# First rounds of a batched scan kernel: weight maxima by a matmul, ranks and scatters in pairs of groups, conv input in other memory, bias on VectorE

## What was changed

In the prologue and the second round the maximum of each weight over partitions is taken by a matmul of ones with a diagonal of the maxima, into PSUM, and a reduction on VectorE; the GpSimd reductions are gone. The arithmetic on mob is split, and its first part comes ahead of the norm statistics. Ranks are in the order of groups (both heads of one group, then the next), and after each pair of groups their indices are cast; each scatter of round 0 waits for its own pair. xs lies in the memory of u. The dt/B/C bias is added by VectorE when it moves that block out of PSUM. The splits of the second and third weight stand at other places of the second round.

```diff
...
-xs = rows[:, 0:2 * (N + 2)].rearrange("p (a n) -> p a n", a=2)
...
-dbc = dsum[:, :, :].rearrange("p h n -> p (h n)")[:, 0:G * NH * NDBC].rearrange("p (g r) -> p g r", g=G)
...
-u = sb("u", [P, KT, HALF])
+u_xs = sb("u_xs", [P, 2 * (N + 2)])
+u = u_xs[:, 0:KT * HALF].rearrange("p (k n) -> p k n", k=KT)
+xs = u_xs[:, :].rearrange("p (a n) -> p a n", a=2)
...
+ones = sb("ones", [P, P])
+w_diag = gt[:, 1, 0:3 * P].rearrange("p (w m) -> p w m", w=3)
+PAIRS = G // 2
@@ SyncE @@
     def fin(a0, a, b, c):
         if isinstance(b, int) and b == 0:
-            sp.wait_ge(s_idx, 1)
+            sp.wait_ge(s_idx, PAIRS)
@@ TensorE @@
     def prologue():
...
+        weight_everywhere(0)
...
     def split_xn(cols):
...
+    def weight_everywhere(w):
+        pe.wait_ge(s_ones, 1)
+        pe.wait_ge(s_wdg, w + 1)
+        nc.tensor.matmul(b_ps[1][:, (w + 1) * P:(w + 2) * P], ones[:, :], w_diag[:, w, :], start=True, stop=True).then_inc(s_wall, 1)
...
+            if isinstance(b, int) and b == 0:
+                weight_everywhere(1)
+                weight_everywhere(2)
...
+        if isinstance(b, int) and hb == 0 and step == 2:
+            pe.wait_ge(s_war, 3)
@@ ScalarE @@
     def prologue():
...
         for part in range(2 * KT):
...
-        act.wait_ge(p_ready, P_NORM + 1)
-        nc.scalar.activation(score_row, p_ps[0:NH * G, 0:P], ACT.Copy).then_inc(p_out, 1)
+            if part == 3:
+                act.wait_ge(p_ready, P_NORM + 1)
+                nc.scalar.activation(score_row, p_ps[0:NH * G, 0:P], ACT.Copy).then_inc(p_out, 1)
...
             if a is not None and m < KT:
...
-                if m == 0:
-                    after(act, s_scat, a * SCAT)
...
-            if isinstance(b, int) and hb == 1:
-                split_weights(1)
...
+            if isinstance(b, int) and hb == 0:
+                split_weights(1)
         elif step == 3:
...
-            if isinstance(b, int) and hb == 1:
+            if isinstance(b, int) and hb == 0:
                 split_weights(2)
...
         if a is not None:
+            after(act, s_scat, a * SCAT)
@@ VectorE @@
-    def token_scores():
-        dve.wait_ge(s_cst, 16)
+    def mobius_norms():
+        dve.wait_ge(s_small, SMALL * 16)
...
+    def token_parts():
+        dve.wait_ge(s_cst, 16)
...
+    def token_scores():
...
-    RANKS_AT = ((0, 2), (2, 6), (6, 8), (8, 8), (8, 8), (8, NH * G))
     def token_ranks(first, last):
...
-        for hg in range(first, last):
-            h, g = hg // G, hg % G
+        for gh in range(first, last):
+            h, g = gh % NH, gh // NH
...
-    def token_rows():
-        step(V.tensor_tensor(cnt[:, 0, :, :], cnt[:, 0, :, :], cnt[:, 1, :, :], ALU.add))
-        step(V.tensor_tensor(cnt[:, 0, :, :], cnt[:, 0, :, :], cnt[:, 2, :, :], ALU.add))
-        step(V.tensor_scalar(cnt[:, 0, 1, :], cnt[:, 0, 1, :], float(ZROWS), None, ALU.add))
-        V.tensor_copy(idx_c[:, :], cnt[:, 0, :, :].rearrange("p h g -> p (h g)"))
-        V.tensor_copy(idx_a[:, :], cnt[:, 0, :, :].rearrange("p h g -> p (h g)")).then_inc(s_idx, 1)
+            if gh % (2 * NH) == 2 * NH - 1:
+                token_rows(g // 2)
+    def token_rows(pair):
+        gs = slice(2 * pair, 2 * pair + 2)
+        step(V.tensor_tensor(cnt[:, 0, :, gs], cnt[:, 0, :, gs], cnt[:, 1, :, gs], ALU.add))
+        step(V.tensor_tensor(cnt[:, 0, :, gs], cnt[:, 0, :, gs], cnt[:, 2, :, gs], ALU.add))
+        step(V.tensor_scalar(cnt[:, 0, 1, gs], cnt[:, 0, 1, gs], float(ZROWS), None, ALU.add))
+        V.tensor_copy(idx_c[:, :].rearrange("p (h g) -> p h g", h=NH)[:, :, gs], cnt[:, 0, :, gs])
+        V.tensor_copy(idx_a[:, :].rearrange("p (h g) -> p h g", h=NH)[:, :, gs], cnt[:, 0, :, gs]).then_inc(s_idx, 1)
...
     def weight_abs(w):
...
+    def weight_diag(w):
+        dve.wait_ge(s_cst, 16)
+        dve.wait_ge(s_wmax, w + 1)
+        V.tensor_scalar(w_diag[:, w, :], ident, w_max[:, w:w + 1], None, ALU.mult).then_inc(s_wdg, 1)
     def weight_scale(w):
...
+        dve.wait_ge(s_wall, 3 if w else 1)
+        V.tensor_reduce(w_in[:, w:w + 1], b_ps[1][:, (w + 1) * P:(w + 2) * P], AX.X, ALU.max).then_inc(s_war, 1)
...
         if a is not None:
-            after(dve, s_scat, a * SCAT)
+            after(dve, a_ready, a * A_USES)
...
-            after(dve, a_ready, a * A_USES)
...
-        if isinstance(a, int) and a == 0:
-            token_ranks(*RANKS_AT[0])
...
             if isinstance(a, int) and a == 0:
-                token_ranks(*RANKS_AT[m + 1])
+                token_ranks(m, m + 1)
...
     def scan_step(b, h, step):
...
         if step == 0:
+            if isinstance(b, int) and hb == 0:
+                for w in (1, 2):
+                    weight_abs(w)
+                    weight_diag(w)
+            if isinstance(b, int) and hb == 1:
+                split_weights(1)
...
-            if isinstance(b, int) and hb == 1:
-                weight_abs(2)
+            if isinstance(b, int) and hb == 0:
+                weight_scale(1)
                 weight_scale(2)
...
-            if isinstance(b, int) and hb == 0:
-                weight_abs(1)
-                weight_scale(1)
...
     def copy_dbc(a):
-        after(dve, s_row, a * G)
+        after(dve, s_scat, a * SCAT)
...
-        V.tensor_copy(dbc.rearrange("p (q g) r -> p g q r", q=NN),
-                      a_ps[A_DBC % A_BANKS][:, :].rearrange("p (g q r) -> p g q r", q=NN, r=P // 2)[:, :, :, 0:NH * NDBC]
-                      ).then_inc(a_out[A_DBC % A_BANKS], 1)
+        part = a_ps[A_DBC % A_BANKS][:, :].rearrange("p (g q r) -> p g q r", q=NN, r=P // 2)
+        bias = dbc_b[:, :].rearrange("p (h r) -> p h r", h=NH).unsqueeze(1).broadcast_to((P, G // NN, NH, NDBC))
+        for q in range(NN):
+            ins = V.tensor_tensor(xtok[:, q * (G // NN):(q + 1) * (G // NN), :, DH:ROW],
+                                  part[:, :, q, 0:NH * NDBC].rearrange("p g (h r) -> p g h r", h=NH), bias, ALU.add)
+            ins.then_inc(s_row, 1) if q == 0 else ins.then_inc(a_out[A_DBC % A_BANKS], 1)
...
         if isinstance(a, int) and a == 0:
-            token_ranks(*RANKS_AT[-1])
-            token_rows()
+            token_ranks(KT, 2 * KT)
         if isinstance(b, int) and b == 0:
-            split_weights(1)
...
                 if a0 is not None and n == 0:
...
+                if isinstance(a, int) and a == 0 and n == 0:
+                    token_ranks(2 * KT + 2 * m, 2 * KT + 2 * m + 2)
...
     def prologue():
+        mobius_norms()
         for kt in range(KT):
...
+        weight_diag(0)
...
+        weight_scale(0)
...
-        weight_scale(0)
+        token_parts()
...
+        token_scores()
...
-        token_scores()
@@ GpSimd @@
 def _(pool):
+    nc.gpsimd.memset(ones[:, :], 1.0).then_inc(s_ones, 1)
...
-    def weight_max(w):
-        pool.wait_ge(s_wmax, w + 1)
-        nc.gpsimd.partition_all_reduce(w_in[:, w:w + 1], w_max[:, w:w + 1], P, bass.bass_isa.ReduceOp.max).then_inc(s_war, 1)
     def prologue():
...
-        weight_max(0)
-        norm_scale(0, None)
...
+        norm_scale(0, None)
...
-            if isinstance(b, int) and hb == 1:
-                weight_max(2)
         elif step == 1:
...
-        elif step == 3 and isinstance(b, int) and hb == 0:
-            weight_max(1)
...
     def scatter(a, g):
-        pool.wait_ge(*a_done(a, A_DBC))
-        nc.gpsimd.tensor_tensor(xtok[:, g, :, DH:ROW], dbc[:, g, :].rearrange("p (h r) -> p h r", h=NH),
-                                dbc_b[:, :].rearrange("p (h r) -> p h r", h=NH), ALU.add).then_inc(s_row, 1)
-        pool.wait_ge(s_row, a * G + g + 1)
+        if isinstance(a, int) and a == 0:
+            pool.wait_ge(s_idx, g // 2 + 1)
+        if g < G // NN:
+            pool.wait_ge(s_row, a + 1)
+        else:
+            pool.wait_ge(*a_done(a, A_DBC))
...
         if a is not None:
-            if isinstance(a, int) and a == 0:
-                pool.wait_ge(s_idx, 1)
-            else:
+            if not (isinstance(a, int) and a == 0):
...
```

More of the change, by code:

```diff
@@ L248, in build @@
         s_wmax = sem("s_wmax")
+        s_ones = sem("s_ones")
+        s_wdg = sem("s_wdg")
+        s_wall = sem("s_wall")
         s_war = sem("s_war")
```

## The computation

```python
x = x + L0(_gn(x), ...)            # x: (8, 512, 32, 32), group norm over 32 groups
x = x + einsum('oi,nihw->nohw', L1_weight, _gn(x)) + L1_bias

def L0(x):                         # heads 2, states 8, N = 1024 tokens
    xz = silu(einsum('oc,bchw->bohw', in_proj_w, x) + in_proj_b)
    x_ssm, res, gate = split(xz, 3, axis=1)
    xf = silu(conv1d_depthwise3(x_ssm, dw_w) + dw_b)
    perm = argsort of a Mobius-mapped score of each token, per head
    x_h = gather(xf, perm)
    dt, B, C = gather(dbc_w @ xf + dbc_b, perm);  dt = softplus(dt)
    y = selective_scan(x_h, dt, -exp(A_log), B, C, Dparam)
    y = gather(y, argsort(perm))
    y = y * silu(gate) + res
    return silu(einsum('oc,bchw->bohw', out_proj_w, y) + out_proj_b)
```

## Baseline

| | |
|---|---|
| median of 3 runs | 1551.01 us (1550.63 to 1556.05) |
| profiled execution, its time and its span | 1557.13 us, 1555.3 us |
| PE busy | 1249.6 us, 80% |
| DVE busy | 819.7 us, 53% |
| ACT busy | 712.5 us, 46% |
| POOL busy | 426.5 us, 27% |
| PE busy in 40 equal slices, tenths | 0645454899989998898898899889968988986 |
| PE busy from 0 to 240 us, from 400 to 1000 us | 109 us, 534 us |

### Profiler output for the unedited kernel

One profiled execution on the slowest core, in us unless ns is written; L12 is line 12 of the kernel. 1 busy time (PEld: TensorE's weight loads), 2 busy tenths in 40 slices (PEclk: granted clock), 3 DMA queues, 4 the chain that ended last, 5 costly groups with the idle time before them and its releaser, 6 DMA issues. The chain is left out here.

```text
span 1555.3 us, 15999 instructions
## 1 busy us (share of the span) xinstructions
PE 1249.6 (80%) x5389; PEld 630.3 (41%) x5389; DVE 819.7 (53%) x1209; ACT 712.5 (46%) x974; POOL 426.5 (27%) x524
## 2 busy tenths in 40 slices
PE   0645454899989998898899898899889968988986
PEld 0222231454435453445345453545345433543442
DVE  4864572736465556555464656555564525354222
ACT  3333442633772465544572375345563445334223
POOL 0032147110822065202612073204610262104200
PEclk9877676999999999999999999999999988998997
DMA  6205207210643037200742037201711073104001
GB/s 212 82 27 172 54 27 253 64 45 1 205 156 82 1 114 246 54 27 15 250 112 63 0 128 231 54 27 61 246 45 38 14 252 76 48 0 162 28 1 55
DMA packets 83169, 144.81 MB, mean 93 GB/s; under 512 B 25504, under 2 KB 58288, under 8 KB 80944
## 3 DMA queue, kind: packets, MB, share of 16 engines
q1 hardware_dynamic: 69392, 109.45, 22.5%
q0 software_dynamic: 12288, 34.68, 6.8%
q10 hardware_dynamic: 1440, 0.05, 0.1%
HBM read 92.18 MB, written 51.98 MB: 93 GB/s over the span
## 5 line engine op out<-in xcount | busy, mean ns | idle before, releaser
L667 PE MATMUL c_ps<-u,out_w 128*128 128x512 f32 x512 | 229.5, 605 | 3.4 <-DVE u L1265 3.4
L531 PE MATMUL c_ps<-xn,in_w 128*128 128x512 f16 x512 | 200.5, 392 | 38.4 <-ACT gt L860 27.1
L532 PE MATMUL c_ps<-xn,in_w 128*128 128x512 f16 x512 | 200.7, 392 | 0.0
L533 PE MATMUL c_ps<-xn,in_w 128*128 128x512 f16 x512 | 200.4, 391 | 0.0
L531 PE MATMUL a_ps<-decay,in_w 128*128 128x512 f16 x256 | 107.4, 420 | 79.8 <-ACT rows_sb L796 69.6
L879 ACT ACTIVATE rt<-c_ps,out_b 128x512 f32<-128x512 f32 x64 | 44.0, 687 | 235.2 <-PE c_ps L667 235.2
L1436 POOL DMA_INDIRECT rows<-rows_sb,idx_a x128 | 139.3, 1088 | 36.9 <-issue 30.5
L667 PEld LDWEIGHTS c_ps<-u,out_w 128*128 128x128 f32 x512 | 99.6, 196 | 122.1 <-issue 114.9
L1377 POOL DMA_INDIRECT yg<-y_rows,idx_c x128 | 127.2, 994 | 38.1 <-issue 37.0
L1273 DVE TENSOR_TENSOR x<-x,rt 128x512 f32<-128x512 f32 x64 | 44.3, 692 | 172.7 <-ACT rt L879 172.7
L1351 POOL TENSOR_TENSOR rs<-gv,cst 128x4 f32<-128x4 f32 (+1 forms) x11 | 14.7, 1333 | 390.3 <-DVE gv L1072 379.2
(11 more groups left out here) (186 smaller groups left out, 2272.4 us busy)
## 6 DMA issues: line engine op xcount, KB each, us to landing
xp<-rows SPq DMA_DIRECT2D x16, 1092.0 KB, 7.9
xa<-in_x SPq DMA_DIRECT2D x8, 2048.0 KB, 10.2
rows_sb<-c_rows SPq DMA_DIRECT2D x64, 256.0 KB, 4.5
y_rows<-xp SPq DMA_DIRECT2D x16, 1024.0 KB, 4.6
x<-in_x SPq DMA_DIRECT2D x32, 512.0 KB, 4.7
out<-x SPq DMA_DIRECT2D x32, 512.0 KB, 3.3
xn<-in_in_w SPq DMA_DIRECT2D x1, 2048.0 KB, 7.9
rows<-rows_sb,idx_a POOLq DMA_INDIRECT x128, 2.6
```

Source lines behind the costliest of these rows:

```text
L531: nc.tensor.matmul(out, w[:, 0, kt, cols], hi[kt], start=kt == 0, stop=False)
L532: nc.tensor.matmul(out, w[:, 0, kt, cols], lo[kt], start=False, stop=False)
L533: mm = nc.tensor.matmul(out, w[:, 1, kt, cols], hi[kt], start=False, stop=kt == KT - 1)
L667: mm = nc.tensor.matmul(c_ps[c_bank(use)][:, :], out_w[:, kt, m * P:(m + 1) * P], u[:, kt, :], start=kt == 0, stop=kt == KT - 1)
```

## Measured

Change in run time: -2.5%.

| | before | after |
|---|---|---|
| median | 1552.37 us (1550.63 to 1556.05, 4 runs) | 1516.79 us (1514.03 to 1517.94, 4 runs) |
| ratio, 95% interval | | 0.9746 (0.9714 to 0.9779) |
| profiled execution, its span | 1557.13 us, 1555.3 us | 1517.94 us, 1516.1 us |
| POOL busy | 426.5 us | 415.4 us |

The account below looks back on a forecast made before the run. TensorE was taken to bound the kernel from the third round on, with the change acting on the first 250 us; 17 + 6 + 2.5 = 25.5 us, plus 1 us in later rounds, gave 1525 us, range 1514 to 1538.

Parts of the forecast that it names:

- the lighter GpSimd in the later rounds: Rounds after the second: less GpSimd work and the conv input's buffer give 1 us together, as loads and gathers gate the conv.
- the price of an addition: Second round: eight bias additions leave GpSimd ahead of the next scatters, 2.5 us in all.
- Ranks and scatters: First round: scatters go out in pairs during ranking; last indices at about 105, landed near 112, sorted-row load 17 us earlier.
- The conv input's own memory: Conv no longer waits for scatters; in later rounds this buffer and the lighter GpSimd give 1 us together.
- The start: Prologue: GpSimd's 11.0 us gap goes, statistics start about 7 us later; first projections 4 us earlier, counted within the 17.
- The second round's weights: Second round: two GpSimd reductions go and weight work shifts into idle time, with new reductions added: 6 us.
- The rival, a slower kernel through bias additions on VectorE: Additions ahead of the norm's shift delay each of eight rounds by some 4 us: 1560 us; chance of slower 0.03.

## Looking back

### Why the prediction was wrong in size: a gain in the later rounds that it put at 1 us

**The main cause.** The kernel gained 39 us (ratio 0.9746) where 26 were forecast; 1551.01 us times the ratio is 1511.6, below the range's 1514. The median of its own four runs, 1516.8 us, lies inside the range, 8 us below the 1525 forecast. The forecast took 25.5 us from the first two rounds and "1 us together" from the later ones. What came was 22 from the first two and, by the ratio, about 17 from the rest. Late in the front of each round VectorE copies into tot, a milestone of the round; the third round's came 22.0 us earlier, the ninth's 40.8, so the rounds between gave 18.9 us in the two traces. The largest single part of the gain is the bias addition that left GpSimd: with it alone put back there, the kernel took 1534.9 us in place of 1516.8, and its fronts were nearly as long as before (140.3 us for five, against 142.7 before and 128.2 after). The term that failed is the lighter GpSimd in the later rounds, put at 1 us at most, with 2.5 more in the second round; the experiment shows 17 to 18 us for the two together.

**Why it was put so low.** The forecast held the later rounds to be bound by TensorE, and said that loads and gathers still gate the conv. But TensorE stood still for 4.4 to 7.3 us in each of the five fronts read, and GpSimd's own stream stands ahead of the loads and gathers: the 16 scatters, then the gathers and a normalised copy of x; and the load of the sorted rows, behind which SyncE issues the next piece of x, waits for the last scatter. In the front traced most closely the scatters took 25.1 us in place of 28.7. GpSimd's normalised copy came 3.7 us earlier in the front, and the load of the sorted rows 1.7 us: it was issued 1.8 us after the last scatter instruction before, and 3.9 after. TensorE's wait for the piece of x fell from 5.4 to 3.8 us. Its standstills of this kind from 270 to 1290 us sum to 27.0 us before, 18.9 after and 28.4 with the bias put back. After the wait of 5.4 us its granted clock was 0.50 for some 3 us, and over a whole front it was 0.88 in the mean before and 0.95 after; a front was shorter by 2.9 us in the mean (14.5 us over five, 8.9 of them standstill and 5.7 busy time of the same matmuls). A smaller error was the price of an addition, read as its busy time, 0.27 us, or 0.33 with its gap. In that round it came to 0.44 us each; in the round with the smallest difference, 1.6 us between the kernels without and with the additions, to 0.20 each. One addition for all eight groups, still on GpSimd, kept nearly all of the gain: 1519.3 us.

**Ranks and scatters: right, a little too high.** Forecast: last indices at 105, scatters landed near 112, the second round 17 us earlier. Measured: 104.3, the load behind the scatters issued at 113.6 in place of 129.3, and the first use of the sorted rows moved by 15.7 us. With all scatters put behind the last indices the kernel took 1529.5 us, 12 to 13 us more, and the milestone of the second round was 12.8 us later.

**The conv input's own memory: right.** It was said to give little. With the input back in the memory of the scattered rows the kernel took 1516.2 us, against 1516.8: nothing that can be measured. The 6.9 us for which VectorE then waits in the second round end before the sorted rows arrive, and those are needed next.

**The start: right.** The later statistics (16.6 in place of 9.0 us) and the vanished 11 us after the partition reduction were weighed against each other at 4 us; it was 5.1. In the trace before, the input of GpSimd's next instruction was ready at 18.1 us, and it started at 28.27. The Trainium skill, GPSIMD Engine Reference, Instruction dispatch, says that the first call into a freshly loaded GpSimd kernel pays about 6 us that no instruction shows. The traces agree with a hidden wait, not with one size or one place: 11.0 us behind the reduction at the start, and in the second round before 6.4 us ahead of a reduction and 6.9 us behind it.

**The second round's weights: too high.** 6 us were forecast; the stretch from the second round's milestone to the third's shrank by 6.2 us, and by the experiments 2.7 of them belong to the weights (with the maxima back on GpSimd and the weight work at its old places the kernel was 4.7 us late at the second milestone and 7.4 at the third, and took 1523.7 us) and 2.2 to the bias (the stretch is 126.1 us after and 128.3 with the bias put back). The error: VectorE's 5.4 us for the second weight's maximum and scale ran while TensorE was still making the scan's output, for which VectorE waited anyway (until 181.2 before; after, it idled 7.7 us there). And a split of a weight was moved onto the path: 4.5 us on VectorE ahead of the second head's scan. Part of what was gained may have come another way. Before, that split ran just as GpSimd began to scatter. Timelines of VectorE and GpSimd before:

```profile
...
218.03 4.53 DVE L1030 SCALAR_TENSOR_TENSOR in_w<-xn,w_in,in_w 128x4096 f16<-128x4096 f32 x1
...
```

```profile
...
218.35 4.25 POOL L1434 TENSOR_TENSOR gate_p<-cst 128x1 f32<-128x1 f32 x1
...
```

A GpSimd multiplication of one element per partition, 0.19 us elsewhere, took 4.25 us and ended within 0.05 us of VectorE's split (222.60 and 222.56). With the weights' maxima and places put back it took 4.35 us again, beside the same split; after the change 1.82 us, beside the shorter split of the last weight. That fits the Trainium skill, GPSIMD Engine Reference, Key points: GpSimd shares its memory interfaces with VectorE and contends with VectorE instructions that read two inputs from SBUF. No run moved the split alone.

**The rival, a slower kernel through bias additions on VectorE: did not happen.** The two additions from PSUM take 0.51 us where the copy took 0.44.

**The sum.** By ratios, each against the changed kernel: bias 17 us, pairs 12, weights and prologue 6, conv input none: 35 of 39 us. By medians: 18.1, 12.7 and 6.9, or 37.7 of 35.6 us. So the parts make up the whole to within the spread. How much of the bias's share falls in which round is less sure: from the third round's milestone to the ninth's it took 1001.8 us before, 998.2 with the bias put back and 998.3 with the conv input put back too, but in kernels without additions between the scatters from 982.9 (after) to 989.1 (one addition) and 990.1 (conv input put back), at nearly equal times. That is 8 to 15 us for the bias in those rounds.

### What to carry to other kernels

An engine that is busy a quarter of the time can still hold the path in one stretch of every round: count the length of its stream from first to last instruction there, with the waits between, and follow what starts at its end. A saving per round counts once for each round, and where it shortens a standstill of TensorE it can also spare some of the half clock behind it. Small instructions between descriptor issues are best merged or moved: here eight of 34 elements cost 1.6 to 3.5 us a round, one of 272 elements 0.7, and the kernel took 1534.9 us with the eight, 1519.3 with the one and 1516.8 with none.

### What the runs showed of the hardware

GpSimd left 11 us idle between its partition reduction and the next ordinary instruction, in both kernels that had the reduction in the prologue (11.02 and 11.09). A GpSimd instruction of one element per partition stood for 4.25 to 4.35 us beside a VectorE instruction with two SBUF inputs of 4096 elements, and ended with it. A standstill of TensorE of some 5 us was followed by a granted clock of 0.50. Not every standstill was: with the bias put back, one of 3.9 us, to 412.97 us, was followed by 1.00 from 413 to 419. One of 3.8 us after the change was followed by 0.50. Busy time around it (start and end, length, busy us of PE, PEld, DVE, ACT and POOL, granted clock, DMA share, GB/s):

```profile
902.00:907.00 5.00, 4.60 (x22) 1.85 (x20) 4.25 (x4) 0.24 (x1) 0.48 (x1) 1.00 1.04 385
907.00:910.00 3.00, 0.00 (x0) 0.00 (x0) 0.27 (x1) 1.57 (x2) 1.37 (x2) 1.00 0.85 306
910.00:913.00 3.00, 2.61 (x7) 0.96 (x8) 2.92 (x4) 2.98 (x4) 1.85 (x2) 0.50 0.68 205
```
